# Padding writes ahead of the first load into a reused tile buffer, and two output writes ahead of the last scatters

### What is the reference?

```python
q, k = elu(x @ Wq.T) + 1, elu(x @ Wk.T) + 1        # 16 heads of 8
v = x @ Wv.T
out = einsum('blhd,blhde->blhe', q, cumsum(einsum('blhd,blhe->blhde', k, v), axis=1))
out = out / clip(einsum('blhd,blhd->blh', q, cumsum(k, axis=1)), 1e-6)
x = layernorm(x + out.reshape(b, l, 128) @ Wo.T)

logits = (rms_norm(x) * router_scale) @ router_w   # 8 experts
top_k_idx = top_k(logits, 2)
combine = one_hot(top_k_idx) * renormalised softmax weights * per_expert_scale
act = gelu(x @ gating_w[e, 0].T) * (x @ gating_w[e, 1].T)   # 256 hidden
ffn = sum over the chosen e of combine[e] * (act @ linear_w[e])
x = layernorm(x + ffn)
```

### What was edited?

The sync engine issues the padding inside the second phase, just before its load of tile 16, and that load is no longer one of those issued together at the start of the phase. GpSimd places the outputs of tiles 0 and 1 before it scatters the last group's rows, where it placed none.

```diff
-POW_AT, ROWS_AT = 0, 0
+POW_AT, ROWS_AT = 0, 2
...
+            def pad():
+                sp.wait_ge(cnt_done, 1)
+                sp.wait_ge(pads_done, 1)
+                end = sp.alloc_register("rows_end")
+                for e in range(E):
+                    sp.reg_load(end, cnt_i[0:1, e:e + 1])
+                    at = sp.snap(end, min_val=0, max_val=SPARE - P)
+                    sp.dma_start(zbuf[bass.ds(at, P), :], pads[:, e, :]).then_inc(padded, 16)
+                sp.dma_start(zbuf[SPARE:, :].rearrange("(b p) r -> p b r", p=P), pads[:, E:, :]).then_inc(padded, 16)
+
             def fetch_phase(p):
-                ahead = range(QUOTA[p], min(QUOTA[p] + 8, QUOTA[p + 1]))
+                ahead = range(QUOTA[p], min(QUOTA[p] + 8, QUOTA[p + 1], BUFS if p < PHASES - 1 else TILES))
...
                 for k in range(ahead.stop, QUOTA[p + 1]):
                     look_up(k)
+                    if k == BUFS:
+                        pad()
                     fetch(k)
-
             fetch_phase(0)
             fetch_phase(1)
-            sp.wait_ge(cnt_done, 1)
-            sp.wait_ge(pads_done, 1)
-            end = sp.alloc_register("rows_end")
-            for e in range(E):
-                sp.reg_load(end, cnt_i[0:1, e:e + 1])
-                at = sp.snap(end, min_val=0, max_val=SPARE - P)
-                sp.dma_start(zbuf[bass.ds(at, P), :], pads[:, e, :]).then_inc(padded, 16)
-            sp.dma_start(zbuf[SPARE:, :].rearrange("(b p) r -> p b r", p=P), pads[:, E:, :]).then_inc(padded, 16)
             fetch_phase(2)
```

### What did one profiled run look like?

How to read it: one execution, slowest core, us unless ns; L and a number is a source line. 1 busy time by engine, 2 the same in 40 slices (tenths; PEclk the granted TensorE clock), 3 DMA queues, 4 the chain that set the end, 5 groups by cost and what they waited for, 6 DMA issues and landing times.

```text
span 214.8 us, 3404 instructions
## 1 busy us (share of the span) xinstructions
PE 161.5 (75%) x780; PEld 115.7 (54%) x780; DVE 147.1 (68%) x517; ACT 91.8 (43%) x310; POOL 133.4 (62%) x120
## 2 busy tenths in 40 slices
PE   3698999876898769985579799930699999970640
PEld 0345765545565455643348577820588888850430
DVE  0468999999899987999667797630156666622670
ACT  2323566436144541336474445620156666520280
POOL 6583559379644998557148757777357666660660
PEclk9999999997599985999556999985589999999597
DMA  5849500000001001001221142245533221115741
GB/s 150 233 90 362 207 14 27 14 0 12 0 0 29 8 19 50 14 17 50 74 70 43 51 89 76 72 128 160 133 95 108 77 61 52 49 37 170 253 125 52
DMA packets 18626, 17.56 MB, mean 82 GB/s; under 512 B 2880, under 2 KB 16192, under 8 KB 18480
## 3 DMA queue, kind: packets, MB, share of 16 engines
q1 hardware_dynamic: 16304, 12.66, 20.6%
q0 software_dynamic: 2304, 4.69, 6.8%
HBM read 10.62 MB, written 6.73 MB: 81 GB/s over the span
## 4 chain that ended last, share of the span: by engine, by line
PE 35%; DVE 20%; issue 12%; POOL 9%; ACT 8%; DMA 8%; SPq 4%; DVEq 0%; POOLq 0%; ACTq 0%
POOL zbuf L476 7%; DVE prod L985 6%; PE bank L733 6%; PE bank L568 4%; DVE num L992 4%; PE bank L555 4%; PE bank L719 3%; PE bank L721 3%; PE bank L720 3%; ACT junk L812 3%; PE bank L741 3%; ACT rows L820 2%; DMA zbuf<-pads 2%; DMA pl<-both 2%; DMA both<-yout,zin 2%
## 5 line engine op out<-in xcount | busy, mean ns | idle before, releaser
L519 POOL DMA_INDIRECT both<-yout,zin x39 | 37.5, 960 | 20.4 <-DVE yout L1273 16.2
L457 POOL TENSOR_TENSOR kv<-v,qk 128x1152 f32<-128x1152 f32 x16 | 35.0, 2189 | 14.1 <-DVE qk L959 14.0
L476 POOL DMA_INDIRECT zbuf<-rows,slot x32 | 31.4, 981 | 14.9 <-issue 8.3
L568 PE MATMUL bank<-kv,C 128*128 128x432 f32 (+1 forms) x96 | 37.8, 534 | 0.0
L568 PEld LDWEIGHTS bank<-kv,C 128*128 128x128 f32 x96 | 18.9, 212 | 15.1 <-issue 14.0
L733 PEld LDWEIGHTS bank<-w_l,actT 128*128 128x128 f32 x156 | 21.5, 196 | 8.7 <-issue 8.2
L733 PE MATMUL bank<-w_l,actT 128*128 x156 | 25.3, 286 | 1.1 <-ACT actT L909 1.1
L985 DVE TENSOR_TENSOR prod<-bank,qk 128x432 f32<-128x432 f32 (+1 forms) x48 | 24.3, 548 | 1.5 <-PE bank L568 1.4
L1273 DVE COPY yout<-bank 128x128 f32<-128x128 f32 x39 | 11.3, 290 | 17.2 <-PE bank L733 17.0
L992 DVE TENSOR_REDUCE num<-prod 128x144 f32<-128x1152 f32 x16 | 21.6, 1353 | 0.5
L719 PE MATMUL bank<-w_hi,zin_hi 128*128 x39 | 20.0, 513 | 2.5 <-DVE zin_lo L1258 2.4
(11 more groups left out here) (139 smaller groups left out, 318.8 us busy)
## 6 DMA issues: line engine op xcount, KB each, us to landing
zin<-zbuf SPq DMA_DIRECT2D x39, 65.0 KB, 1.9
w_g<-in_gate_w SPq DMA_DIRECT2D x4, 512.0 KB, 6.3
pl<-both SPq DMA_DIRECT2D x8, 256.0 KB, 4.7
xTs<-in_xT SPq DMA_DIRECT2D x16, 64.0 KB, 2.1
w_l<-in_lin_w SPq DMA_DIRECT2D x1, 1024.0 KB, 9.6
out<-pl SPq DMA_DIRECT2D x8, 128.0 KB, 1.8
both<-yout,zin POOLq DMA_INDIRECT x39, 2.3
zbuf<-pads SPq DMA_DIRECT2D x8, 65.0 KB
```

What stands on the lines that cost most here:

```text
L457: pool.tensor_tensor(kv[:, s, :].rearrange("p (h e d) -> p h e d", e=HE, d=HD), a, b, ALU.mult).then_inc(kv_done, 1)
L476: pool.indirect_dma_start(zbuf, bass.IndirectOffsetOnAxis(ap=slot[:, g, r, j:j + 1].bitcast(U32), axis=0), rows[:, GROUP * g + j, r, :], N ...
L519: pool.indirect_dma_start(both, bass.IndirectOffsetOnAxis(ap=zin[:, b, D + 1:D + 2].bitcast(U32), axis=0), yout[:, b, :], None).then_inc(p ...
L568: pe.matmul(pre_ps[b][:, 0:c1 - c0], const("tri"), kv[:, s, c0:c1], start=True, stop=True)\
```

### How fast was the old version?

| What | Value |
|---|---|
| Time, median of 3 | 216.91 us |
| The profiled execution's own time, its span | 216.6 us, 214.8 us |
| TensorE matmul busy | 161.5 us, 75% of the span |
| VectorE busy | 147.1 us, 68% |
| GpSimd busy | 133.4 us, 62% |
| ScalarE busy | 91.8 us, 43% |
| Output writes of GpSimd (L519) | 39, 960 ns each; the first at 135.43, the last at 192.05 us |
| From one output write to the next while they queue | 1.265 us |
| Time of one tile on TensorE, from 157.70 us on | 1.48 us |
| Time of the two tiles started at 152.33 and 155.43 us | 3.10 and 2.27 us |
| Granted TensorE clock 130 to 140, 145 to 155, 155 to 160, 160 to 195 us | 1.00, 0.50, 0.80, 1.00 |
| Sync engine: issue of the nine padding DMAs | 138.3 to 145.8 us |

### Did it help?

New time over old: 0.9488, so faster.

The kernel with the change takes 206.15 us (median of 10 runs, 204.23 to 208.83) against 217.31 us before (median of 10, 214.88 to 219.73). The ratio is 0.9488, with a 95% interval of 0.9435 to 0.954: faster by 5.1%.

The account below looks back on a forecast made before the run. It took TensorE's 10.7 us wait for tile 17, behind late padding, as the hole, and GpSimd's output writes as the new limit: 216.9 - 10.4 = 206.5 us, range 204.5 to 209.5.

Parts of the forecast that it names:

- What bounds the kernel before: Before the change, TensorE waits 10.7 us for tile 17, behind padding held up by tile 16's wait for GpSimd's first output write.
- GpSimd becomes the limit: GpSimd's output writes: third starts at 136.1 us, 36 steps of 1.265 us put the last at 181.6, against 192.05; gains 10.4 us.
- TensorE's own end: TensorE's tiles: about 10 us of waiting and 2.4 us of halved clock go, so its last tile ends near 179 us.
- The rival of the prediction, a clock that stays at half: Last 22 tiles on TensorE at 2.27 instead of 1.48 us: 17 us more, about 224 us; slower by over 1%: chance 0.03.
- The tail: The stretch behind the last output write: its 22 us stay unchanged.

### Why was the prediction right?

The forecast was 206.5 us, 10.4 us off 216.9; 206.15 us was measured, 11.2 us off 217.31 in the same comparison. So the total agrees a little better than the gain does, as the kernel before was measured 0.4 us slower this time. The main cause of the gain is that the padding, and with it the load of tile 17 and all tiles behind it, no longer waits for the output write of tile 0, which stood behind eight row scatters on GpSimd. TensorE's 10.7 us wait for a tile load fell to 1.5 us. Counted from the start of the power on GpSimd ahead of the last scatters, the last padding write went out at 14.1 us instead of 23.3, and the last output write at 59.51 us instead of 70.01. With the two early output writes kept but the padding held back until the scatters had landed, TensorE waited 9.2 us again and that stretch was 69.22 us.

Point by point:

- **What bounds the kernel before: right.** The chain was the output write of tile 0, the load of tile 16, the padding, the load of tile 17. Freeing either of the two links that were tried was nearly enough. The padding moved alone brought 8.65 us of the 10.50 (stretch 61.36 us), the two output writes moved alone 10.03 us (59.98 us), although then the padding stood at its old place in the program: with buffer 0 free at once, the sync engine reached it early. The prediction judged the change as a whole and didn't say that its parts do nearly the same thing.
- **GpSimd becomes the limit: right, and to 0.1 us.** The sum was a first scatter 0.65 us later, a third output write 14.06 us after the power's start, and 36 steps of 1.265 us, which gives 59.6 us. Measured: 0.66, 13.97 and 59.51 us. In the changed kernel itself TensorE's chain ends within 0.2 us of GpSimd's, so it took two further kernels to show that GpSimd's queue can set the end by itself. With the 455 KB write into the spare tiles sent before the expert phase, the last output was ready 2.1 us earlier and the end of the output writes stayed, at 59.38 us. With two clears added on GpSimd to that kernel, 1.9 us in all, it moved by 1.9, to 61.29 us. For the changed kernel itself the two remain too close to be called apart: in one execution of it with two clears added (211.78 us) TensorE waited 0.66 and 1.98 us for tiles 16 and 17 and ended last.
- **TensorE's own end: mis-sized by about 2 us.** The prediction had TensorE wait 0.6 us, for tile 17, and be done near 179 us, which is 57.0 us after the power's start and 2.6 us ahead of GpSimd's last write. Measured was 58.73 us. Two loads came late. The prediction passed over tile 16, whose load the change puts behind the nine padding writes: it was issued 0.7 us after the 455 KB write and took 4.88 us, and TensorE waited 1.5 us for it. And the padding landed about 19.4 us after the power's start, where the forecast's 139.5 us is 17.5, mostly because its issue began 1.6 us later by that count. So the load of tile 17 went out at 140.10 us and came just as TensorE ended tile 16; a wait for it was hidden behind the other. With the 455 KB write sent early both were gone, and the last output was ready 2.1 us earlier. All this cost next to nothing in the time, because GpSimd's queue ended later still, by 0.2 us; that the limit left just this much room was luck.
- **The rival of the prediction, a clock that stays at half: didn't come.** The granted clock was 1.00 (2.4 GHz) in every 5 us window from 115 to 185 us. In before it fell to 0.50 during the long wait, and the two tiles after it took 2.90 and 2.31 us from first matmul to first matmul (3.10 and 2.27 in the prediction, which reads them in the chain of waits). That the wait, and not the matmuls beside it, had cost the clock agrees with the trace: nearly unbroken work at full clock went on for 31 us before (160 to 191 us; the prediction said 40) and for 39 us after (140 to 179 us). A wait of 2.0 us was enough to lose the clock in the kernel with the padding moved alone: 0.50 from 141 to 143 us, back at 1.00 by 145, and three tiles of 2.57, 2.17 and 1.81 us. With the two output writes moved alone TensorE waited 2.3 us and kept 1.00.
- **The tail: right.** From the last output write's start to the end it took 22.79 us against 22.75.

The prediction put its whole gain, 10.4 us, into one stretch, from the power to the last output write, and there 10.50 us were measured. The two profiled executions differ by another 1.5 us ahead of it, in work that the change doesn't touch. The kernel with the padding alone and the one with the padding held late had that early start too (120.33 and 120.39 us), the one with the output writes alone did not (121.89). The medians differ by 11.2 us, between the 10.5 us of the stretch and the 12.0 us of the spans; where their other 0.7 us come from stays open.

### What carries over to other kernels?

Where a queue issues in order, look at what stands in front of a step and not only at what the step itself waits for: here a load that waited for a free buffer held up padding whose counts had been ready for 13 us. When two changes free the same wait, price them one at a time, as the second may be worth little: here 0.5 us of 10.5 when it is the earlier padding, 1.9 us when it is the two output writes. And once a long wait goes, add up the job counts of every other engine from the same starting point: the new limit was GpSimd's 47 DMAs at 1.265 us each, and an engine that ends 2 us before it can lose 2 us without any cost.

### What did the runs show of the hardware?

- A 65 KB load issued 0.7 us behind a 455 KB write on the same queue landed after 4.88 us, against 1.96 us for the load that ended the wait in before. Issued 2.8 us behind that write (the padding moved alone) it took 3.15 us, and with the write sent 88 us earlier 2.2 us, and TensorE didn't wait for it. The Trainium skill, page "DMA: Bandwidth & Descriptors", section "Queues, rings and completion order", says that each DMA engine takes a queue's descriptors in ring order; by that a small load stands behind the large write ahead of it, and these three times agree. They don't tell ring order from plain lack of room, as the DMA engines as a whole were 97% busy from 136 to 137 us.
- The nine padding writes, 455 KB and eight of 65 KB, landed 4.71 us after the last issue in before, 4.93 us where they were held back until the last scatters had landed, and 5.63 us with the two output writes moved alone. Why they took longer there wasn't tried.
- While they queued, GpSimd's indirect DMAs of 128 rows came every 1.265 us in every trace here, whether they scattered rows or placed outputs, and a clear of 1.08 us between two of them lengthened the step by 0.93 us, to 2.19 us.
- The power ahead of the last scatters started at 120.3 to 120.5 us in three profiled executions, in which the mean granted clock from 50 to 60 us was 0.83, and at 121.9 and 122.0 us in two, in which it was 0.66. It started at 123.0 and 123.1 us in the two with the 455 KB write sent early, also at 0.66, and at 123.2 us in the one with two clears added to the whole change, at 0.54. Apart from the early write no edit acts before that point. What sets the clock there is open, and so is whether the early write costs the 1 us.
- A wait of TensorE of 2.0 us, in the kernel with the padding moved alone, was followed by a granted clock of 0.50 from 141 to 143 us; one of 2.3 us, with the two output writes moved alone, and one of 1.5 us, with the whole change, by none below 1.00.
